# The last v tiles and the third output quarter of the last group move behind the last projections, and the last quarter of Wo goes into the buffer of Wv

## What was changed

The last set of v (`v`, -1, 3) leaves slots 126 and 127 and goes to slot 128. The third output quarter of the last group (`o`, -1, 2) leaves slot 128 and goes to slots 129 and 130. The last quarter of Wo is loaded into the buffer of Wv once the last v tile is made, in slot 129, and W2 for the last group goes into the buffer of Wo once the third output quarter is made, in slot 131. Before, it was the other way round: W2 in the buffer of Wv (slot 128), the last quarter of Wo in its own (slot 129).

```diff
+LAST_TILES = {
+    14: ([("o", 0, 1, 2), ("o", 0, 1, 3)], []),
+    15: ([], []),
+}
 END_TILES = {
-    0: ([("o", -1, 2, 0), ("o", -1, 2, 1)], [("o", -1, 2, 2), ("o", -1, 2, 3)]),
+    0: ([("v", -1, 3, 0), ("v", -1, 3, 1)], [("v", -1, 3, 2), ("v", -1, 3, 3)]),
+    1: ([("o", -1, 2, 0), ("o", -1, 2, 1)], []),
+    2: ([("o", -1, 2, 2), ("o", -1, 2, 3)], []),
...
             if g == GROUPS:
                 tiles = END_TILES.get(h, none)[at]
+            elif g == GROUPS - 1 and h in LAST_TILES:
+                tiles = LAST_TILES[h][at]
...
-            return 64 * (5 * n + 1 if kind == "h" else 5 * (n // SETS) - 3 + n % SETS)
+            return 64 * (5 * n + (0 if n == GROUPS - 1 else 1) if kind == "h" else 5 * (n // SETS) - 3 + n % SETS)
...
+            def load_last_o(part):
+
+                if part == 0:
+                    sp.wait_ge(*made("v", GROUPS * SETS - 1, HT - 1))
+                sp.dma_start(block_both("v", part), parts["o"][H - SET + part]).then_inc(S["wv_in"], 16)
+
             def load_last_w2(part):
                 if part == 0:
-                    sp.wait_ge(*made("v", GROUPS * SETS - 1, HT - 1))
-                sp.dma_start(block_both("v", part), parts_w2[part]).then_inc(S["wv_in"], 16)
+                    sp.wait_ge(*made("o", GROUPS * SETS - 2, HT - 1))
+                sp.dma_start(block_both("o", part), parts_w2[part]).then_inc(S["wo_in"], 16)
...
-                if h == (1 if g == GROUPS else 2) and g > 1:
+                if h == 2 and 1 < g < GROUPS:
                     for part in range(SET):
                         load_o(g * SETS - 1, part)
...
-                if U == UNITS:
+                if U == UNITS + 1:
+                    for part in range(SET):
+                        load_last_o(part)
+                if U == UNITS + 3:
                     for part in range(SET):
                         load_last_w2(part)
...
             def make_o(s, t):
+                wo = w_big["v" if s == GROUPS * SETS - 1 else "o"]
                 if t == 0:
-                    if s < SETS:
+                    if s == GROUPS * SETS - 1:
+                        pe.wait_ge(S["wv_in"], 64 * (GROUPS - 1) * SETS + 64)
+                    elif s < SETS:
...
             def dense(g, t):
-                w2 = w_big["v" if g == GROUPS - 1 else "o"]
+                w2 = w_big["o"]
                 if t == 0:
-                    if g == GROUPS - 1:
-                        pe.wait_ge(S["wv_in"], 64 * (GROUPS - 1) * SETS + 64)
-                    else:
-                        pe.wait_ge(S["wo_in"], wo_loads("h", g))
+                    pe.wait_ge(S["wo_in"], wo_loads("h", g))
```

More of the change, by code:

```diff
@@ L1100, in make_o @@
                 three(ring_bank("o", s, t)[:], [(og_hi[:, (SET * s + j) % OG_RING, cols], og_lo[:, (SET * s + j) % OG_RING, cols],
-                                                 w_big["o"][:, 0, j, :], w_big["o"][:, 1, j, :]) for j in range(SET)]
+                                                 wo[:, 0, j, :], wo[:, 1, j, :]) for j in range(SET)]
                       ).then_inc(made_sem("o", s, t), 1)
```

## The program it belongs to

```python
h = einsum(x, cond_weights[subject])                  # per row of the batch
q, k, v, g = h @ Wq, h @ Wk, h @ Wv, silu(h @ Wg)      # 512 -> 16 heads x 128
beta = sigmoid(h @ Wb + bb)
q, k = layernorm(silu(causal_conv(q))), layernorm(silu(causal_conv(k)))
S_t = (1 - b_t) * S_{t-1} + b_t * outer(v_t, k_t)      # scan over the 64 tokens
o_t = S_t @ q_t
x = x + (o * g) @ Wo                                   # 2048 -> 512
y = x @ W2.T + scaling * (x @ A.T) @ B.T               # dense layer and adapter
x = x + ternary_ffn(y)                                 # rows quantised to 8 bits
```

## Baseline

| | |
|---|---|
| time, median of 3 runs | 2634.05 us (2629.78 to 2638.0) |
| the profiled execution's own time | 2636.07 us |
| its span in the profile | 2634.3 us |
| mean granted TensorE clock | 0.969 |
| TensorE busy | 2468.4 us, 94% |
| VectorE busy | 1610.8 us, 61% |
| ScalarE busy | 1075.1 us, 41% |
| GpSimd busy | 781.0 us, 30% |

### Its profile

The page is one execution under the profiler, slowest core; times in us unless marked ns, Lnnn a source line. Parts: engine busy times, 40 slices in busy tenths (PEclk is TensorE's granted clock), DMA queues, the critical chain, the costliest instruction groups (busy, mean ns, idle before and its releaser), DMA issues. The chain is left out here.

```text
span 2634.3 us, 38353 instructions
## 1 busy us (share of the span) xinstructions
PE 2468.4 (94%) x14280; PEld 1859.6 (71%) x14280; DVE 1610.8 (61%) x2648; ACT 1075.1 (41%) x1615; POOL 781.0 (30%) x636
## 2 busy tenths in 40 slices
PE   5777888999999999999999999999999999999976
PEld 4555666777777777777777777777777777777754
DVE  2544445667666756667566765667656675667653
ACT  3444433444344534444444434444434433444321
POOL 2345433222222222232233222332322232233221
PEclk8888889999999999999999999999999999999987
DMA  6667566657666676666757576666766577666650
GB/s 170 236 220 244 198 225 220 224 177 244 228 205 200 199 235 223 218 204 205 257 186 232 194 246 201 226 196 201 264 200 222 171 234 236 193 214 210 228 170 16
DMA packets 339298, 551.38 MB, mean 209 GB/s; under 512 B 110762, under 2 KB 135338, under 8 KB 339114
## 3 DMA queue, kind: packets, MB, share of 16 engines
q1 hardware_dynamic: 339114, 548.93, 63.3%
HBM read 495.08 MB, written 53.74 MB: 208 GB/s over the span
## 5 line engine op out<-in xcount | busy, mean ns | idle before, releaser
L519 POOL TENSOR_TENSOR og_lo<-gt,og_hi 128x512 fp32r<-128x512 f32 x128 | 179.1, 1399 | 1124.6 <-ACT og_hi L990 1124.6
L1043 PE MATMUL pj_b<-ht_hi,wk 128*128 128x512 f32 x1024 | 358.6, 412 | 44.5 <-POOL wk L509 34.9
L1043 PE MATMUL pj_a<-ht_hi,wq 128*128 128x512 f32 x1024 | 361.3, 414 | 24.7 <-ACT gt L983 11.1
L1043 PE MATMUL pj_a<-ht_hi,wg 128*128 128x512 f32 x1024 | 354.6, 407 | 15.3 <-DMA wg<-parts_g 9.8
L794 DVE SCALAR_TENSOR_TENSOR y_q<-pj_a,conv,y_q 128x504 f32<-128x504 f32 (+2 forms) x384 | 281.1, 732 | 134.7 <-ACT y_q L966 125.4
L1043 PE MATMUL ring<-wo,og_hi 128*128 128x512 f32 x1024 | 325.5, 399 | 5.2 <-issue 5.2
L1043 PE MATMUL ring<-wv,ht_hi 128*128 128x512 f32 x1024 | 321.0, 395 | 9.1 <-POOL wv L509 9.1
L794 DVE SCALAR_TENSOR_TENSOR y_k<-pj_b,conv,y_k 128x504 f32<-128x504 f32 (+2 forms) x384 | 281.5, 733 | 74.3 <-ACT y_k L966 64.8
L515 POOL TENSOR_TENSOR y_k<-y_k,sq_k 128x512 f32<-128x512 f32 x128 | 170.3, 1331 | 502.7 <-DMA sq_k<-m_rows 502.7
L1043 PEld LDWEIGHTS pj_b<-ht_hi,wk 128*128 128x128 f32 x1024 | 199.1, 194 | 148.4 <-issue 52.0
L1043 PEld LDWEIGHTS pj_a<-ht_hi,wq 128*128 128x128 f32 x1024 | 197.9, 193 | 74.0 <-issue 13.4
(11 more groups left out here) (179 smaller groups left out, 4630.1 us busy)
## 6 DMA issues: line engine op xcount, KB each, us to landing
wq<-parts_q SPq DMA_DIRECT2D x112, 512.0 KB, 4.1
wk<-parts_k SPq DMA_DIRECT2D x112, 512.0 KB, 6.3
wg<-parts_g SPq DMA_DIRECT2D x112, 512.0 KB, 6.1
wv<-parts_v SPq DMA_DIRECT2D x112, 512.0 KB, 6.6
wo<-parts_o SPq DMA_DIRECT2D x112, 512.0 KB, 6.7
sq_q<-m_rows SPq DMA_DIRECT2D x128, 256.0 KB, 3.6
sq_k<-m_rows SPq DMA_DIRECT2D x128, 256.0 KB, 4.5
sq_q<-r_rows SPq DMA_DIRECT2D x128, 256.0 KB, 3.7
```

What stands on the lines that cost most here:

```text
L519: G.tensor_tensor(og_lo[:, u % OG_RING, :], gt[:, u % GT_RING, :], og_hi[:, u % OG_RING, :].bitcast(F32), ALU.subtract).then_inc(S["oglo"], 1)
L1043: last = T.matmul(psum, a, b, start=start and n == 0 and m == 0, stop=stop and n == len(pairs) - 1 and m == 2)
```

## Timing with the edit

About level: a run takes 0.42% less time than it did.

The changed kernel takes 2623.62 us as the median of 6 runs (2622.28 to 2625.85), against 2634.91 us for 6 runs of the kernel before. The ratio is 0.9958, with a 95% interval of 0.9945 to 0.9971: 0.42% faster, or 11.1 us (7.6 to 14.5). The profiled execution took 2625.85 us, its span is 2624.1 us and the mean granted clock 0.974.

The account below looks back on a forecast made before the run. TensorE limits up to its last projection, then a chain over all engines and DMA. Gains of 9.8, 1, 0 and 1 us were put together as 10 to 12, taken as 10.5: 2623.5 us, range 2617 to 2630.

Parts of the forecast that it names:

- the means come 9.8 us earlier: Last group, up to TensorE's last projection: moving four v tiles saves 11.3 us, less about 1.5 us of work they hid.
- means to variance stays, less 1 us: Last pair: four v tiles replace four equal-cost output tiles, so 17.86 us stay, less perhaps 1 us as W2 no longer precedes the write.
- variance to score is latency and stays at 15.06 us: Last pair, from variance to the score that waits for normalised k: the 15.06 us are latency and do not change.
- the filled waits give back 1 us of slow clock: Output tiles in the 7.42 us wait and the gap before keep TensorE busier; half the slow stretch may go, for 1 us.
- The way to the other side: Weight loads delay small transfers and late v tiles delay the variance, 6 us each: 2636, no faster; given little weight.

## Afterwards

### Why the prediction was right, and where a step missed

The main cause of the 11 us: TensorE is the limit up to its last projection, and behind it the layer norm of the last pair of units sets the end, a chain from the means over the variance to the scores, over all engines and with two round trips through DRAM. The change starts that chain 10.0 us sooner, by taking four v tiles out from ahead of it. And it keeps TensorE from holding the chain up, by moving four output tiles (a quarter of Wo) from its first half, means to variance, into its second half, where TensorE had waited 7.4 us for the normalised k and 4.5 us for the attention's weights. Neither move does it alone. With v moved and the output quarter left where it was, the kernel took 0.9993 of the time before (0.9980 to 1.0005): the means came 10.0 us sooner, but means to variance grew from 17.86 to 25.71 us. With the output quarter moved alone it was 0.9981 (0.9969 to 0.9993). With both it was 0.9958 (0.9945 to 0.9971), and 0.9944 (0.9929 to 0.9959) with the buffers of the last two loads swapped back.

- That the means come 9.8 us earlier: right. It was 10.02 us, from 36.36 to 26.34 us behind the means of the pair before. (These are the common point of the traces, ahead of anything that was moved.) The 11.3 us of the four v tiles less about 1.5 us was put together from the tiles' own duration and the work that they had hidden. What came to light of the latter is a wait of 1.02 us for the attention's weights.
- That means to variance stays, less 1 us since the load of W2 no longer stands ahead of the write of the means: this step missed. It was 2.61 us less (17.86 to 15.25), and the reason given failed. With only the two loads placed as in the changed kernel, the broadcast of the means was issued 1.72 us after the write and not 6.30 us, and still TensorE began the variance right behind its tiles; the kernel took 0.9993 (0.9981 to 1.0005) of the time before. Two other things make up the 2.61 us. First, before, TensorE waited 2.21 us ahead of the output tiles for the low-order part of an earlier head from GpSimd, which v tiles don't need; in its place stand 1.21 us ahead of the attention that reads the v just made. That leaves 1.00 us, so the size of this part was right by luck. Second, the first two output tiles ran at a granted clock of 0.77 before and at 1.00 in the run with the loads placed anew alone, behind the same wait, which is 1.64 us; the v tiles in their place ran at 1.00 too. That this second part is an effect of the change is not shown.
- The freed write is not worthless now, though. In the changed kernel the last squares were ready 0.3 us before the variance, against 1.7 us before. With 6.30 us from the write to its broadcast, and not the 3.47 us that it took, the variance would have come some 2.5 us later, by an estimate from these distances (6.30 - 3.47 - 0.3); no run has the moved tiles and that delay together.
- That variance to score is latency and stays at 15.06 us: nearly, and not for that reason alone. It was 15.57 us, and 14.26 to 17.58 us in the experiments. Two changes nearly cancel. The broadcast of the reciprocal roots follows their write after 1.74 us, not 2.89 us, since the last quarter of Wo is loaded earlier. And from the landed broadcast (the start of q's normalisation, 2560.14 before and 2550.20 after) to the score it takes 4.72 us, not 3.27 us. The second half is also nearly full of TensorE's work now: it is idle there for 0.53 us ahead of one attention and 0.91 us ahead of the score. With only the output quarter moved, it took 2.5 us more than before, and nearly all of it is TensorE at a granted clock of 0.53, after waits of 5.19 and 2.15 us.
- That the filled waits give back 1 us of slow clock: right. The score that had taken 1.12 us took 0.69 us, and the distance from it to the last score went from 4.57 us at a granted clock of 0.50 to 3.26 us at 1.00, 1.31 us less.
- The way to the other side, loads that hold up the small transfers and v tiles made just ahead of their reader, with 6 us each: the loads did not show. The write of the reciprocal roots was issued 8.0 us behind the load of Wo, and its broadcast 1.74 us later. The late v cost the 1.21 us above.

The parts sum to 13.8 us in the traces, and the times moved by 11.1 us with an interval of 7.6 to 14.5 us. Without the 1.64 us of clock that no run ties to the change, the traces give 12.2 us. The forecast's own terms summed to 11.8 us (9.8 + 1 + 0 + 1), and it took 10.5 us out of 10 to 12 without giving a reason for the lower value. That 2623.5 us came within 0.2 us of the 2623.62 us measured is luck: the interval is 7 us wide. Means to variance, taken for a smaller term than it was, is most of what the sum lacks against the traces. That the loads of a big matrix hold up a small write behind them was seen (6.30 against 1.72 us to the following broadcast). The Trainium skill, page "DMA: Bandwidth & Descriptors", section "Queues, rings and completion order", says that each DMA engine takes the descriptors of a ring in their order, and the trace agrees with it by these two numbers. It simply was not what the variance waited for in the kernel before.

### What to carry to other kernels

Where a loop limited by one engine runs out into a chain of latencies, look for work of that engine that the chain doesn't need yet, and move it behind the last piece that the chain does need; but then the place where it lands must be a wait and not a stretch in which the engine is the limit again. Here eight tiles between means and variance gave nothing and four gave everything, so the tail has to be planned by its stretches and not by its total idle time. A transfer that is plainly delayed in the trace is worth nothing until it ends last. But each such transfer has a margin, and a change can use it up: here it shrank from 1.7 to 0.3 us.

### What the runs showed of the hardware

The granted clock is not a function of the program alone: in 29 executions of the kernel before, its mean was 0.967 to 0.972. The kernel before and the one with only the transfers changed have the same work and the same wait of 2.21 us ahead of the output tiles. In one trace the tiles behind it were granted 0.77 of full speed over 7.3 us, a mix of the two levels of 1.2 and 2.4 GHz, and in the other 1.00 over 5.6 us. Whether the transfers have a part in it, no run tells, so 1.6 us of such a difference can't be put down to a change.

A small write (8 KB) behind four loads of 512 KB each in SyncE's order was held up for some microseconds. The broadcast that waits for it was issued 6.30 us after it with the first of the loads 3.0 us ahead of the write, 2.89 us with the loads 6.7 us ahead, and 1.74 us with them 8.0 us ahead, which is what it took with no load ahead (1.72 us).

The first 2490 us or so, whose code and tiles are the same in all six kernels, took between 2489.60 us (transfers alone) and 2498.45 us (v moved alone) to the common point. That is 8.9 us, nearly as much as the gain measured here. The distance from a common point inside the trace told the kernels apart where single spans would have misled.
